# Layer norm of a feed-forward block: means and deviations taken by TensorE products with constant matrices, or by transposes and VectorE's statistics

## The chip, the cores and the metric

The kernel runs on one core of one Trainium2 chip. The metric is the device time of one execution in microseconds (us). Five engines work at once, each through its own list of instructions in order, and wait for each other through semaphores: TensorE (PE; its weight loads are listed as PEld), VectorE (DVE), ScalarE (ACT), GpSimd (POOL) and SyncE (SP).

## What is computed

Sixteen sequences of 128 tokens, 128 features each, first get a gated cross-attention, then two layers of windowed self-attention with a gated feed-forward block. What the change touches is the norm ahead of each feed-forward block:

```python
x = x + o @ wo
h = shift_token(x)
mu = h.mean(-1, keepdims=True)
var = h.var(-1, keepdims=True)
h = (h - mu) / jnp.sqrt(var + 1e-05) * lg + lb
h = h @ w1 + b1
a, g = jnp.split(h, 2, axis=-1)
h = a * jax.nn.gelu(g, approximate=False)
x = x + h @ w2 + b2
```

`lg` and `lb` have one value per feature; `w1` is 128 x 682, `w2` is 341 x 128. All data is float32.

## The kernel before

**Items and groups.** An item is one sequence in one layer: 32 items, 16 per layer. Attention is done item by item, the feed-forward block for groups of four items (`GB = 4`), so there are 8 groups (G = 0 to 7), four per layer. `xs` holds the residual stream transposed: features on the partitions, tokens along the free dimension, with the token shift built into its layout. `hn` holds the normed tokens of four groups in the same layout; `stg` and `ot` stage the output.

**Order.** Every engine runs a hand-written loop `pipeline(step, first, end)` over steps n. In step n each engine does the stages that are due, each for its own item: `at(5)` is item n+5 (query projection), `at(4)` is item n+4 (row transposes), `at(3)` scores and maxima, `at(2)` values and inverses, `at(1)` transposed weights, `at(0)` attention and output projection. `in_step(n, k)` gives the group G that is due k steps after its first item's step n = 4G. Nothing is scheduled dynamically: the order of the code is the order on the engine. One step of TensorE is, in this order: `attend` (L697), `project_q` (L423), `out_proj` (L704), `weights_T` (L645), `project_k` and `project_v` (L423), `scores_` (L672), `rows_T` (L645). Every fourth step the feed-forward matmuls of a group (`hidden` L586 and L587, `back` L621) stand between them. The last two items and the last two groups (6 and 7) are written out in `tail_step`. The engines' loops run shifted against each other: VectorE is still in step 4G+3 when TensorE is in step 4G+4.

**The norm of a group.** TensorE multiplies `xs` by `cen`, which is the identity minus 1/128 everywhere (`deviation`, L714, one 512-column product). ScalarE squares the result (`dev_square`, L951), VectorE copies it to `hn` (`dev_out`, L1191). TensorE multiplies the squares by `ones`, filled with 1/128 (`variance`, L730), so that every partition holds the variance of every token. ScalarE takes the logarithm and the exponential (`dev_rstd`, L955 and L959), and GpSimd multiplies `hn` by that (`normed_h`, L367). One PSUM bank, `FB`, serves the deviation, the variance, and later the products of `back`. In the tail the last group's norm is `tail_deviation` (L721), `tail_variance` (L726), `tail_rstd`. Earlier, GpSimd scales the first feed-forward weights by `lg` (`scaled_w1`, L324).

**What stands beside it.** The cross-attention works on four groups g of four sequences; its stages (`tokens_T` L481, `x_scores`, `values`, `out_T` L542, `residual` L1124, `add_bias` L336 and others) are placed by `x_at(n, k)` in the steps up to n = 6. `unread(k)` (L407) issues k matmuls whose results nobody reads. `out_T(3)` uses the bank `FB` in step 5 and `final_T(0)` and `final_T(1)` (L738, the output's transposes) use it in steps 25 and 29: those are the steps n = 4G+5 of the groups 0, 5 and 6, and they wait for `lnl_done` so that the bank has been read.

Of the kernel before, what the change touches and what calls it, by code (L numbers as in the profile page):

```python
# [36 lines left out]
DEPTH = 2  # L37
# [32 lines left out]
def build(nc, x, ctx_768, pack, small, tabs, wqkv, wo, w1, w2, out):  # L70
    ctx = ExitStack()
    with ctx:
# [15 lines left out]
        class Carve:  # L88
# [23 lines left out]
        cen = sb("cen", [128, 128])  # L112
        epst = sb("epst", [128, 1])
# [49 lines left out]
        dsq, lnl, rstd = (sb(n, [D, GB * N]) for n in ("dsq", "lnl", "rstd"))  # L163
# [47 lines left out]
        dev_ps, d2_ready, dv_out, var_ps, lnl_done, rstd_ready, hn_ready = (  # L211
            sem(n) for n in ("dev_ps", "d2_ready", "dv_out", "var_ps", "lnl_done", "rstd_ready", "hn_ready"))
        cen_ok = sem("cen_ok")
# [73 lines left out]
        def _(pool):  # L287
# [32 lines left out]
            def scaled_w1():  # L320
                pool.wait_ge(ld_w1, 16)
                pool.wait_ge(ld_small, 16)
# [39 lines left out]
            def normed_h(G):  # L362

                pool.wait_ge(dv_out, G + 1)
                pool.wait_ge(rstd_ready, G + 1)
                h = hn[:, G % NG * GB:(G % NG + 1) * GB, :].rearrange("p b n -> p (b n)")
                T(h, h, rstd[:], ALU.mult).then_inc(hn_ready, 1)  # L367

            def step(n, at, on):
# [10 lines left out]
                if n == -8:  # L380
                    context_in(2)
                    normed(2)
                    context_in(3)
                    normed(3)
                    scaled_w1()
                if (G := group_at(n, 7)) is not None:
                    normed_h(G)
# [13 lines left out]
        def _(pe):  # L401
# [107 lines left out]
            def x_scores(g):  # L509
# [6 lines left out]
                if g == 0:  # L516
                    unread(10)
# [38 lines left out]

            def constants_out():
                pe.wait_ge(set_out, 4)
                pe.wait_ge(bob_sum, 1)
                pe.wait_ge(ld_wqkv[0], 16)  # L560
# [6 lines left out]
            def hidden(G, c, n):  # L567
# [56 lines left out]
            def tail_rows(G):  # L624
# [3 lines left out]
                pe.wait_ge(lnl_done, GROUPS)  # L628
# [78 lines left out]
            def deviation(G):  # L707
                g = G % NG
                pe.wait_ge(x_upd, 2 * GB * (G + 1))
                if G > 0:  # L710
                    pe.wait_ge(f_upd, 2 * G + 2)
                else:
                    pe.wait_ge(x_res, NG * GB)
                mm(quad(ps[:, FB, :]), cen[:], xs[:, g * GB:(g + 1) * GB, 0:N], start=True, stop=True).then_inc(dev_ps, 1)  # L714

            def tail_deviation(G):

                g = G % NG
                pe.wait_ge(x_upd, 2 * GB * (G + 1))
                pe.wait_ge(ot_ready, NG - 2)  # L720
                mm(quad(ps[:, FB, :]), cen[:], xs[:, g * GB:(g + 1) * GB, 0:N], start=True, stop=True).then_inc(dev_ps, 1)  # L721

            def tail_variance(G):

                pe.wait_ge(d2_ready, G + 1)
                mm(ps[:, OB, :], ones[:], dsq[:], start=True, stop=True).then_inc(var_ps, 1)  # L726

            def variance(G):
                pe.wait_ge(dv_out, G + 1)
                mm(ps[:, FB, :], ones[:], dsq[:], start=True, stop=True).then_inc(var_ps, 1)  # L730
# [10 lines left out]
            def step(n, at, on):  # L741
# [16 lines left out]
                if (G := in_step(n, 4, GROUPS - 1)) is not None:  # L758
                    deviation(G)
# [22 lines left out]
                if (G := in_step(n, 4, GROUPS - 1)) is not None:  # L782
                    variance(G)
# [11 lines left out]
            def tail_step(n, at, on):  # L795
# [8 lines left out]
                else:  # L804
# [27 lines left out]
        def _(act):  # L832
# [116 lines left out]
            def dev_square(G):  # L949
                act.wait_ge(dev_ps, G + 1)  # L950
                A(dsq[:], ps[:, FB, :], ACT.Square).then_inc(d2_ready, 1)  # L951

            def dev_rstd(G):
                act.wait_ge(var_ps, G + 1)
                A(lnl[:], ps[:, FB, :], ACT.Ln, bias=epst[:]).then_inc(lnl_done, 1)  # L955
                act.wait_ge(lnl_done, G + 1)
# [10 lines left out]

            def tail_rstd(G):
                act.wait_ge(var_ps, G + 1)
                A(lnl[:], ps[:, OB, :], ACT.Ln, bias=epst[:]).then_inc(lnl_done, 1)  # L970
                act.wait_ge(lnl_done, G + 1)
                act.wait_ge(hn_ready, G)
                A(rstd[:], lnl[:], ACT.Exp, scale=-0.5).then_inc(rstd_ready, 1)

            def step(n, at, on):
# [21 lines left out]
                if (G := in_step(n, 5, GROUPS - 1)) is not None:  # L997
                    dev_rstd(G)
# [12 lines left out]
                if (G := in_step(n, 4, GROUPS - 1)) is not None:  # L1011
# [327 lines left out]
```

## Time and profile before

| what | value |
|---|---|
| device time, median of 3 runs (lowest to highest) | 381.65 us (381.0 to 381.99) |
| span of the profiled execution, first to last instruction | 380.0 us |
| mean granted TensorE clock | 0.982 of full speed |
| TensorE busy (matmuls) | 357.8 us, 94% |
| ScalarE busy | 317.9 us, 84% |
| VectorE busy | 285.1 us, 75% |
| GpSimd busy | 220.2 us, 58% |

The profiled execution has its span only; the device times of the three runs lie 1.0 to 2.0 us above it. Busy shares are averages over the span. The stretch from group to group in the middle of the run repeats every 38.9 us; the cross-attention at the start, and the tail, have limits of their own.

### The profile page before, as it was taken

How to read it: one execution, taken by the hardware profiler on the slowest of the kernel's cores; microseconds unless marked ns; L12 is line 12 of the kernel's file. 1: busy time of each engine (PE TensorE's matmuls, PEld its weight loads, DVE VectorE, ACT ScalarE, POOL GpSimd, SP SyncE). 2: the span in 40 equal slices, each digit the busy share in tenths (PEclk: the TensorE clock that was granted, in tenths of full speed). 3: DMA queues.
4: the chain of work that ended last, by engine and by line, in shares of the span. 5: the costliest groups of instructions: out<-in, count | busy, mean ns of one | idle time of the engine just before them, and what ended most of it. 6: DMA issues, size and time to landing. Idle time of an engine off the chain costs nothing.

```text
span 380.0 us, 8962 instructions
## 1 busy us (share of the span) xinstructions
PE 357.8 (94%) x3014; PEld 233.0 (61%) x3014; DVE 285.1 (75%) x1098; ACT 317.9 (84%) x914; POOL 220.2 (58%) x232
## 2 busy tenths in 40 slices
PE   6987699998999999999999999999999999998896
PEld 5875375676765466656665565657665666475554
DVE  3666897997999579777987697869785978574343
ACT  3356488999989899989999899989998999799561
POOL 1576748667758466755776477737682778164110
PEclk9699898999999999999999999999999999999999
DMA  7900000000000000000000000000000000000001
GB/s 238 346 16 1 2 1 1 2 3 3 2 2 2 2 0 2 3 0 2 2 3 1 2 3 1 2 1 3 2 2 0 3 2 0 29 3 0 29 0 57
DMA packets 2546, 7.30 MB, mean 19 GB/s; under 512 B 413, under 2 KB 653, under 8 KB 2501
## 3 DMA queue, kind: packets, MB, share of 16 engines
q1 hardware_dynamic: 1701, 4.41, 3.4%
q10 hardware_dynamic: 720, 1.99, 1.6%
q8 instruction: 25, 0.41, 0.5%
q0 software_dynamic: 80, 0.33, 0.3%
q14 instruction: 20, 0.16, 0.1%
HBM read 5.68 MB, written 1.05 MB: 18 GB/s over the span
## 4 chain that ended last, share of the span: by engine, by line
PE 63%; ACT 21%; DVE 3%; POOL 2%; issue 2%; DVEq 0%; ACTq 0%; POOLq 0%
PE ps L423 18%; ACT pp L928 7%; PE ps L645 7%; PE ps L704 7%; PE ps L672 6%; PE ps L697 5%; PE ps L586 5%; PE ps L621 4%; PE ps L587 4%; ACT rT L942 2%; ACT vv L947 2%; PE ps L714 2%; ACT oT L938 2%; ACT sqr L847 2%; ACT pT L933 2%
## 5 line engine op out<-in xcount | busy, mean ns | idle before, releaser
L423 PE MATMUL ps<-wqkv_raw,xs 128*128 128x512 f32 x192 | 101.7, 632 | 4.0 <-DVE sn L1156 4.0
L928 ACT ACTIVATE pp<-pp,nm 128x128 f32<-128x128 f32 x256 | 99.1, 394 | 0.0
L348 POOL TENSOR_TENSOR cs<-cs,sn 128x512 f32<-128x512 f32 x64 | 81.5, 1274 | 8.2 <-DVE sn L1156 7.6
L341 POOL TENSOR_TENSOR pp<-pp,pri 128x512 f32<-128x512 f32 x64 | 66.5, 1039 | 20.6 <-DVE pri L1179 19.9
L1172 DVE CUSTOM_DVE_ANT_0 pp<-ps,tb,rr 128x128 f32<-128x128 f32 x256 | 74.4, 348 | 0.6
L1153 DVE TENSOR_TENSOR cs<-ps,ctab 128x512 f32<-128x512 f32 x64 | 44.0, 688 | 13.8 <-ACT sqr L847 13.5
L360 POOL TENSOR_SCALAR ssc<-ss 128x16 f32<-128x16 f32 x32 | 7.8, 244 | 79.9 <-DVE ss L1164 79.9
L928 ACT ACTIVATION_READ_ACCUMULATOR pp<-pp,nm 128x1 f32 x256 | 49.6, 194 | 0.0
L423 PEld LDWEIGHTS ps<-wqkv_raw,xs 128*128 128x128 f32 x192 | 31.4, 191 | 29.2 <-issue 23.1
L672 PEld LDWEIGHTS ps<-rT 64*128 64x128 f32 x512 | 31.8, 191 | 23.4 <-issue 23.4
L1164 DVE TENSOR_REDUCE ss<-sqr 128x16 f32<-128x1024 f32 x32 | 38.5, 1203 | 10.1 <-ACT sqr L847 9.9
L704 PEld LDWEIGHTS ps<-oT,wo_raw 128*128 128x128 f32 x256 | 32.7, 192 | 21.0 <-ACT oT L938 12.8
L1156 DVE TENSOR_TENSOR sn<-ps,stab 128x512 f32<-128x512 f32 x64 | 43.6, 681 | 0.0
L847 ACT ACTIVATE sqr<-ps 128x512 f32<-128x512 f32 x64 | 37.7, 589 | 4.4 <-PE ps L423 4.2
L704 PE MATMUL ps<-oT,wo_raw 128*128 128x128 f32 x256 | 34.8, 279 | 4.6 <-ACT oT L938 4.5
L672 PE MATMUL ps<-rT 64*128 64x128 f32 x512 | 37.9, 288 | 0.7 <-ACT pT L933 0.7
L355 POOL TENSOR_TENSOR cs<-cs,rr 128x512 f32<-128x512 f32 x32 | 33.3, 1042 | 7.8 <-ACT rr L856 6.4
L933 ACT ACTIVATE pT<-ps 128x1024 f32<-128x1024 f32 x32 | 32.4, 1014 | 4.2 <-PE ps L645 4.2
L697 PE MATMUL ps<-pT,vv 128*64 128x128 f32 x512 | 35.0, 279 | 0.0
L942 ACT ACTIVATE rT<-ps 128x1024 f32<-128x1024 f32 x32 | 32.4, 1014 | 2.8 <-PE ps L645 2.8
L1200 DVE SCALAR_TENSOR_TENSOR uu<-ps,b_all,gl 128x512 f32<-128x512 f32 (+1 forms) x24 | 17.9, 749 | 19.9 <-ACT gl L966 19.9
L697 PEld LDWEIGHTS ps<-pT,vv 128*64 128x64 f32 x512 | 27.3, 137 | 3.1 <-issue 0.9
(143 smaller groups left out, 587.7 us busy)
## 6 DMA issues: line engine op xcount, KB each, us to landing
wqkv_raw<-in_wqkv_dram SPq DMA_DIRECT2D x2, 768.0 KB, 15.5
out_dram<-shared SPq DMA_DIRECT2D x4, 256.0 KB, 2.3
w_raw<-in_w_dram ACTq DMA_DIRECT2D x1, 682.0 KB, 8.6
xt<-in_x_dram SPq DMA_DIRECT2D x2, 256.0 KB, 7.0
wo_raw<-in_wo_dram ACTq DMA_DIRECT2D x1, 512.0 KB, 10.9
xt<-in_x_dram SPq DMA_DIRECT2D x1, 512.0 KB, 12.1
w_raw<-in_w_dram ACTq DMA_DIRECT2D x1, 384.0 KB, 14.2
ct<-in_ctx_dram SPq DMA_DIRECT2D x2, 180.0 KB, 7.8
```

Of the source, the lines that this page charges most:

```text
L341: T(pp[m.j][:, a, :, :], pp[m.j][:, a, :, :], pri[m.j][:, a * 4:a * 4 + 4].unsqueeze(2).to_broadcast([128, PAIRS, 128]), ALU.mult).then_in ...
L348: T(cs[m.j][:, part], cs[m.j][:, part], sn[m.j][:, part], ALU.add).then_inc((aq_done, ak_done)[s], 1)
L423: mm(ps[:, bank, :], xs[:, m.b, 0:N], wqkv_raw[:, m.layer, part * INNER:(part + 1) * INNER], start=True, stop=True).then_inc((q_ps, k_ps, ...
L672: last = mm(ps[:, SA + a, c * 128:(c + 1) * 128], rT[m.j][r, c, :], rT[m.j][r, PAIRS + c, :], start=True, stop=True)
L697: last = mm(ps[a * 64:a * 64 + 64, OB, c * 128:(c + 1) * 128], vv[m.j][:, h * DH:(h + 1) * DH], pT[m.j][:, a * PAIRS + c, :], start=True, ...
L704: last = mm(ps[:, OB, Y], wo_raw[:, m.layer, c, :], oT[m.j][:, c, :], start=(c == 0), stop=(c == PAIRS - 1))
L847: A(sqr[m.j][:, s * INNER:(s + 1) * INNER], ps[:, s, :], ACT.Square).then_inc((sqq_done, sqk_done)[s], 1)
L928: A(pp[m.j][:, a, c, :], pp[m.j][:, a, c, :], ACT.Exp, bias=nm[m.j][:, a * 4 + c:a * 4 + c + 1], scale=-1.0, accum_out=psum_[m.j][:, a * 4 ...
L933: A(pT[m.j][:].rearrange("p c (a n) -> p a c n", n=64), ps[:, SA:SA + 2, :].rearrange("p a (c n) -> p a c n", n=64), ACT.Copy).then_inc(pt ...
L1153: V.tensor_tensor(heads(cs[m.j], s), ps[:, QB + s, :].rearrange("p (h d) -> p h d", d=DH), ctab[:, m.layer, s, :].unsqueeze(1).to_broadcas ...
L1156: V.tensor_tensor(sn[m.j][:, part].rearrange("p (h u e) -> p h u e", u=2, e=32), turned, stab[:, m.layer, s, :].rearrange("p (u e) -> p u ...
L1172: last = V.tensor_tensor_reduce(out=pp[m.j][:, a, c, :], in0=ps[:, SA + a, c * 128:(c + 1) * 128], in1=msk[:], scale=rr[m.j][:, h:h + 1], ...
```

## The change

The group's norm is built from other pieces. TensorE transposes the four sequences of `xs` (`tokens_of_h`: four 128x128 transposes into `FB`, tokens on the partitions). VectorE takes statistics of each token from PSUM (`h_statistics`: four `bn_stats`, a marker write, four `bn_aggr`). ScalarE turns the variances, a 128x4 tile, into reciprocal deviations (`h_rstd`). TensorE transposes each of the four columns, read with a step of zero as a 128x128 tile (`rstd_rows`), which puts the value of each token on every partition of `FB`. VectorE multiplies that by `xs` into `hn` (`h_scaled`). The mean is not subtracted from the tokens any more: `w1` is multiplied by a centring matrix with `lg` folded in, once at the start (`scaled_centre` on VectorE, four matmuls `centred_w1` on TensorE in place of eight of ten `unread` products, four copies `w1_out` on ScalarE); `scaled_w1` and `normed_h` leave GpSimd. The waits on `lnl_done` of `out_T(3)` and `final_T` become waits on `hn_ready`, so on `h_scaled`.

```diff
-            def scaled_w1():
-                for l in range(DEPTH):
-                    T(w1g[:, l, :], w1_raw[:, l, :], lgb[:, 0, l:l + 1].to_broadcast([D, 2 * HID]), ALU.mult).then_inc(layer_w1, 1)
...
-                T(h, h, rstd[:], ALU.mult).then_inc(hn_ready, 1)
...
                 if g == 0:
-                    unread(10)
+                    centred_w1()
+                    unread(2)
...
                 if g == NG - 1:
-                    pe.wait_ge(lnl_done, 1)
+                    pe.wait_ge(hn_ready, 1)
...
+                for l in range(DEPTH):
+                    for s in range(2):
+                        mm(ps[:, (SA, SB, TQ, TK)[2 * l + s], 0:HID], cen_g[:, l, :], w1_raw[:, l, s * HID:(s + 1) * HID],
+                           start=True, stop=True).then_inc(w1_ps, 1)
...
+                for i in range(GB):
+                    last = tr(ps[:, FB, i * N:(i + 1) * N], xs[:, g * GB + i, 0:N], idn)
+                last.then_inc(hT_ps, 1)
+
+            def rstd_rows(G):
+
+                pe.wait_ge(rh_ready, G + 1)
+                for i in range(GB):
+                    last = tr(ps[:, FB, i * N:(i + 1) * N], rh[:, i:i + 1].to_broadcast([N, D]), idn)
+                last.then_inc(rT_row_ps, 1)
...
                 if g < NG - 1:
-                    pe.wait_ge(lnl_done, NG + g + 2)
+                    pe.wait_ge(hn_ready, NG + g + 2)
...
                 if (G := in_step(n, 4, GROUPS - 1)) is not None:
-                    deviation(G)
+                    tokens_of_h(G)
+                if (G := in_step(n, 5, GROUPS - 1)) is not None:
+                    rstd_rows(G)
...
-                if (G := in_step(n, 4, GROUPS - 1)) is not None:
-                    variance(G)
...
+            def h_rstd(G):
+                act.wait_ge(h_moments, GB * G + GB)
+                A(lnh[:], hmv[:, :, 1], ACT.Ln, bias=epst[:]).then_inc(h_ln, 1)
+                act.wait_ge(h_ln, G + 1)
                 if G > 0:
-                    act.wait_ge(hn_ready, G)
-                A(rstd[:], lnl[:], ACT.Exp, scale=-0.5).then_inc(rstd_ready, 1)
+                    act.wait_ge(rT_row_ps, G)
+                A(rh[:], lnh[:], ACT.Exp, scale=-0.5).then_inc(rh_ready, 1)
...
-            def dev_out(G):
+            def h_statistics(G):
+
+                dve.wait_ge(hT_ps, G + 1)
+                for i in range(GB):
+                    V.bn_stats(hst[:, i, :], ps[:, FB, i * N:(i + 1) * N]).then_inc(h_stats, 1)
+                apart(V, h_stats, GB * G + GB, 6)
+                for i in range(GB):
+                    V.bn_aggr(hmv[:, i, :], hst[:, i, :]).then_inc(h_moments, 1)
+
+            def h_scaled(G):
+
                 g = G % NG
-                dve.wait_ge(d2_ready, G + 1)
-                V.tensor_copy(hn[:, g * GB:(g + 1) * GB, :].rearrange("p b n -> p (b n)"), ps[:, FB, :]).then_inc(dv_out, 1)
+                dve.wait_ge(rT_row_ps, G + 1)
+                V.tensor_tensor(hn[:, g * GB:(g + 1) * GB, :], quad(ps[:, FB, :]), xs[:, g * GB:(g + 1) * GB, 0:N],
+                                ALU.mult).then_inc(hn_ready, 1)
...
                 if on(2):
                     inverse(at(2), 1)
+                if (G := in_step(n, 5, GROUPS - 1)) is not None:
+                    h_scaled(G)
...
                 if (G := in_step(n, 3, GROUPS - 1)) is not None:
-                    dev_out(G)
+                    h_statistics(G)
```

On TensorE, two steps of a group in the middle of the run (n = 4G+4 and 4G+5) stand so before the change; L714 is the deviation and L730 the variance:

```order
L697 MATMUL ps<-pT,vv 64x128 x8
L423 MATMUL ps<-wqkv_raw,xs 128x512
L714 MATMUL ps<-xs,cen 128x512
L704 MATMUL ps<-oT,wo_raw 128x128 x4
L645 MATMUL ps<-pk_,pp 128x64 x16
L423 MATMUL ps<-wqkv_raw,xs 128x512 x2
L730 MATMUL ps<-dsq,ones 128x512
L672 MATMUL ps<-rT 128x128 x8
L645 MATMUL ps<-pk_,cs 128x64 x16
L697 MATMUL ps<-pT,vv 64x128 x8
L423 MATMUL ps<-wqkv_raw,xs 128x512
L704 MATMUL ps<-oT,wo_raw 128x128 x4
```

And so in the changed kernel, whose line numbers differ (L409 is the projection, L703 the output projection); L717 is `tokens_of_h` and L724 `rstd_rows`:

```order
L696 MATMUL ps<-pT,vv 64x128 x8
L409 MATMUL ps<-wqkv_raw,xs 128x512
L717 MATMUL ps<-pk_,xs 128x128 x4
L703 MATMUL ps<-oT,wo_raw 128x128 x4
L644 MATMUL ps<-pk_,pp 128x64 x16
L409 MATMUL ps<-wqkv_raw,xs 128x512 x2
L671 MATMUL ps<-rT 128x128 x8
L644 MATMUL ps<-pk_,cs 128x64 x16
L696 MATMUL ps<-pT,vv 64x128 x8
L409 MATMUL ps<-wqkv_raw,xs 128x512
L724 MATMUL ps<-pk_,rh 128x128 x4
L703 MATMUL ps<-oT,wo_raw 128x128 x4
```

The second piece has moved from ahead of the scores in step 4G+4 to ahead of the output projection in step 4G+5.

On VectorE, the end of step 4G+3 and the start of the next one before the change; L1191 is the copy to `hn`, L1186 adds an item's attention output to `xs`:

```order
L1153 TENSOR_TENSOR cs<-ps,ctab 128x512
L1156 TENSOR_TENSOR sn<-ps,stab 128x512
L1191 COPY hn<-ps 128x512
L1153 TENSOR_TENSOR cs<-ps,ctab 128x512
L1156 TENSOR_TENSOR sn<-ps,stab 128x512
L1186 TENSOR_TENSOR xs<-ps,xs 64x128 x2
L1179 RECIPROCAL pri<-psum 128x4
L1164 TENSOR_REDUCE ss<-sqr 128x16
```

In the changed kernel the same place is this, with the statistics where the copy was:

```order
L1150 TENSOR_TENSOR cs<-ps,ctab 128x512
L1153 TENSOR_TENSOR sn<-ps,stab 128x512
L1189 BN_STATS hst<-ps 128x6 x4
L261 MEMSET mark_v 128x1
L1192 BN_AGGR hmv<-hst 128x2 x4
L1150 TENSOR_TENSOR cs<-ps,ctab 128x512
L1153 TENSOR_TENSOR sn<-ps,stab 128x512
L1183 TENSOR_TENSOR xs<-ps,xs 64x128 x2
```

Two steps on, in VectorE's step 4G+5, the product stands between the reciprocal and the sums of squares, where nothing of the norm stood:

```order
L1150 TENSOR_TENSOR cs<-ps,ctab 128x512
L1153 TENSOR_TENSOR sn<-ps,stab 128x512
L1183 TENSOR_TENSOR xs<-ps,xs 64x128 x2
L1176 RECIPROCAL pri<-psum 128x4
L1198 TENSOR_TENSOR hn<-ps,xs 128x512
L1161 TENSOR_REDUCE ss<-sqr 128x16
```

`h_scaled` therefore follows the addition of item 4G+5's attention output, which waits for that item's output projection.

## Rows read from the trace of the kernel before

**Rows 1.** Busy time of each engine in one group's stretch: start:end, then us and count.

```profile
224.77:263.70 38.93, 38.57 (x335) 23.70 (x335) 30.96 (x115) 36.22 (x105) 24.56 (x26) 1.00 0.01 2
```

**Rows 2.** Timeline of TensorE, group 3: start us, us, engine, line; idle before it in brackets.

```profile
224.61 1.02 PE L714 MATMUL ps<-xs,cen 128*128 128x512 f32 x2
225.46 1.05 PE L704 MATMUL ps<-oT,wo_raw 128*128 128x128 f32 x8
...
228.91 1.02 PE L730 MATMUL ps<-dsq,ones 128*128 128x512 f32 x2
229.87 1.16 PE L672 MATMUL ps<-rT 64*128 64x128 f32 x16
...
233.93 1.16 PE L704 MATMUL ps<-oT,wo_raw 128*128 128x128 f32 x8 [0.33 <-ACT oT L938]
...
235.66 1.98 PE L423 MATMUL ps<-wqkv_raw,xs 128*128 128x512 f32 x4
```

**Rows 3.** Timeline of TensorE, step 25: the output's four transposes and the scores.

```profile
315.33 0.60 PE L738 MATMUL ps<-pk_,shared 128*128 128x128 f32 x4
315.87 1.16 PE L672 MATMUL ps<-rT 64*128 64x128 f32 x16
```

**Rows 4.** Timeline of ScalarE, group 3: square, logarithm, then the next transposes' copy.

```profile
226.09 0.59 ACT L951 ACTIVATE dsq<-ps 128x512 f32<-128x512 f32 x1
...
231.15 0.67 ACT L955 ACTIVATE lnl<-ps,epst 128x512 f32<-128x512 f32 x1
...
232.38 1.00 ACT L942 ACTIVATE rT<-ps 128x1024 f32<-128x1024 f32 x1
```

**Rows 5.** Timeline of ScalarE: the logarithm of a 128x4 tile in the cross-attention.

```profile
112.71 0.29 ACT L913 ACTIVATE lnv<-mv,epst 128x4 f32<-128x4 f32 x1
```

**Rows 6.** Timeline of VectorE, group 3: the copy, the next piece, a later key rotation.

```profile
226.71 0.69 DVE L1191 COPY hn<-ps 128x512 f32<-128x512 f32 x1 [0.55 <-ACT dsq L951]
227.32 0.68 DVE L1153 TENSOR_TENSOR cs<-ps,ctab 128x512 f32<-128x512 f32 x1
...
234.12 0.69 DVE L1156 TENSOR_TENSOR sn<-ps,stab 128x512 f32<-128x512 f32 x1
```

**Rows 7.** Timeline of VectorE, step 4: first of four `bn_stats`; what follows the `bn_aggr`.

```profile
109.77 0.29 DVE L1130 BATCH_NORM_STATS2 bst<-xt 128x6 f32<-128x128 f32 x1
...
110.97 0.58 DVE L1186 TENSOR_TENSOR xs<-ps,xs 64x128 f32<-64x128 f32 x2
```

**Rows 8.** Timeline around `out_T(3)`, step 5, and VectorE in step 25.

```profile
119.47 0.60 PE L542 MATMUL ps<-pk_,shared 128*128 128x128 f32 x4
120.29 1.19 DVE L1164 TENSOR_REDUCE ss<-sqr 128x16 f32<-128x1024 f32 x1
124.21 1.10 PE L586 MATMUL ps<-hn,w1g 128*128 128x512 f32 x2 [0.47 <-ACT rT L942]
...
315.70 1.20 DVE L1164 TENSOR_REDUCE ss<-sqr 128x16 f32<-128x1024 f32 x1
```

**Rows 9.** Timeline of the prologue around GpSimd's scaling of `w1`.

```profile
35.40 2.60 POOL L324 TENSOR_TENSOR w1g<-w_raw,sm 128x682 f32<-128x682 f32 x2
36.66 1.21 DVE L1164 TENSOR_REDUCE ss<-sqr 128x16 f32<-128x1024 f32 x1
39.31 1.13 DVE L1124 SCALAR_TENSOR_TENSOR xt<-ps,xrt,xt 128x128 f32<-128x128 f32 x4 [1.44 <-POOL xt L336]
```

**Rows 10.** Timeline of the prologue where the centring's matmuls and copies are added.

```profile
21.39 0.63 PE L481 MATMUL ps<-pk_,shared 128*128 128x128 f32 x4 [0.75 <-ACT shared L902]
...
25.35 0.75 ACT L881 ACTIVATE shared<-ps,pk_ 96x480 f32<-96x480 f32 x1 [1.66 <-PE ps L488]
```

**Rows 11.** Busy time in a stretch, as in Rows 1; the granted clock is third from the end.

```profile
44.00:46.00 2.00, 2.00 (x18) 1.44 (x18) 2.00 (x4) 1.67 (x4) 0.87 (x3) 0.50 0.00 0
```

**Rows 12.** Timeline of the tail: VectorE's two gates, TensorE's first output rows.

```profile
361.04 1.41 DVE L1200 SCALAR_TENSOR_TENSOR uu<-ps,b_all,gl 128x512 f32<-128x512 f32 x2
...
363.94 1.13 PE L630 MATMUL ps<-pk_,shared 128*128 128x128 f32 x8
```

More of the change, by code:

```diff
@@ L162, in build @@
         oT = sb2("oT", [128, PAIRS, N])
-        dsq, lnl, rstd = (sb(n, [D, GB * N]) for n in ("dsq", "lnl", "rstd"))
+        hst, hmv = sb("hst", [N, GB, 6]), sb("hmv", [N, GB, 2])
+        lnh, rh = sb("lnh", [N, GB]), sb("rh", [N, GB])
         gl = sb("gl", [128, 3, 512])
@@ L705, in out_proj, with tokens_of_h @@
                 last.then_inc(y_ps, 1)
-            def deviation(G):
+            def tokens_of_h(G):
                 g = G % NG
                 pe.wait_ge(x_upd, 2 * GB * (G + 1))
-                if G > 0:
+                if G == 0:
+                    pe.wait_ge(x_res, NG * GB)
+                elif G < GROUPS - 1:
                     pe.wait_ge(f_upd, 2 * G + 2)
                 else:
[L713 to L730, printed above, removed]
+                    pe.wait_ge(ot_ready, NG - 2)
+                for i in range(GB):
[6 more added lines that the diff above has]
+                last.then_inc(rT_row_ps, 1)
             def final_T(g):
@@ L947, in v_rows, with w1_out @@
                 A(vv[m.j][:], ps[:, TQ, :], ACT.Copy).then_inc(v_ready, 1)
[L949 to L956, printed above, removed]
-                if G > 0:
-                    act.wait_ge(hn_ready, G)
-                A(rstd[:], lnl[:], ACT.Exp, scale=-0.5).then_inc(rstd_ready, 1)
+            def h_rstd(G):
+                act.wait_ge(h_moments, GB * G + GB)
+                A(lnh[:], hmv[:, :, 1], ACT.Ln, bias=epst[:]).then_inc(h_ln, 1)
+                act.wait_ge(h_ln, G + 1)
+                if G > 0:
+                    act.wait_ge(rT_row_ps, G)
+                A(rh[:], lnh[:], ACT.Exp, scale=-0.5).then_inc(rh_ready, 1)
+            def w1_out(l):
+                for s in range(2):
+                    act.wait_ge(w1_ps, 2 * l + s + 1)
+                    A(w1g[:, l, s * HID:(s + 1) * HID], ps[:, (SA, SB, TQ, TK)[2 * l + s], 0:HID], ACT.Copy).then_inc(layer_w1, 1)
             def chunk(G, c):
@@ L986, in step @@
                     context_affine(g)
+                if n == -7:
+                    w1_out(1)
                 if on(4):
@@ L1010, in step @@
                     weights(at(2), 1)
-                if (G := in_step(n, 4, GROUPS - 1)) is not None:
-                    dev_square(G)
                 if (g := x_at(n, 11)) is not None:
@@ L1085, in constants, with scaled_centre @@
                 V.tensor_copy(ub[:], ps[0:DC + 1, TK, 0:1]).then_inc(set_out, 1)
+            def scaled_centre():
+                dve.wait_ge(ld_small, 16)
+                for l in range(DEPTH):
+                    V.tensor_scalar(cen_g[:, l, :], cen[:], lgb[:, 0, l:l + 1], None, ALU.mult).then_inc(cen_ready, 1)
             def ffn_constants():
@@ L1281, in _ @@
             gate(G, 1)
-            dev_out(G + 1)
+            h_statistics(G + 1)
             unshifted(G + 1)
+            h_scaled(G + 1)
             gate(G, 2)
```

45 lines of the change are left out of this document (20 added, 25 removed).

## The prediction

> **What bounds the kernel now.** I read the busy times by stage first. In the repeating stretch from one deviation to the next, 38.93 us, TensorE's matmuls fill 38.57 us, ScalarE 36.22, VectorE 30.96, GpSimd 24.56 [rows 1]. The first number says that TensorE issues almost without a gap; so what counts there is what TensorE is given to do, and any wait that appears in its list. Four groups (1 to 4) run like this one. Second I read TensorE's timeline inside a group. The only idle time that it names is 0.33 us, ahead of the output projection of step 4G+5, and ScalarE's copy oT ends it [rows 2]. Third, ScalarE's timeline says why that copy is late: logarithm and exponential of a 512-wide tile stand ahead of it and of rT, and take from 231.15 to 232.38, 1.23 us [rows 4]. Last I read the prologue, the steps in which the cross-attention uses the bank FB, and the tail, because the change touches each of them and none is limited as the middle is.
>
> **TensorE's pieces.** The deviation takes 0.85 us of TensorE's order (224.61 to 225.46), the variance 0.96 (228.91 to 229.87) [rows 2]. In their place stand two sets of four 128x128 transposes. The trace has such a set, the output's, ahead of the same scores as the variance: 315.33 to 315.87, 0.54 us [rows 3]. Ahead of an output projection, as both new sets stand, it should be a little less, as the deviation is against the variance; I take 0.5. So TensorE gets 0.85 + 0.96 - 2 x 0.5 = 0.8 us per group less. What the trace does not have is a transpose of a column read with step zero. From below the bound is 0.43 (0.54 less the 0.11 by which the place differs), from above the output projection's four ordinary 128-column products, 1.05 [rows 2]. The operand is again one 128x128 tile, so 0.54 is the nearest row.
>
> The Trainium skill, in "Perfetto Trace Analysis", section "Matmuls", says that larger matmuls are more efficient than smaller ones. By that rule eight small instructions in place of two of 512 columns would lose; [rows 3] against [rows 2] says the contrary for transposes, 0.54 against 0.96 with the same neighbour, and by the rule the sum below would have no gain on TensorE.
>
> **ScalarE's pieces.** The square (0.59 us) goes, and the 1.23 us become a logarithm and an exponential of 128x4; the cross-attention's logarithm of that size takes 0.29 [rows 5], so I take at most 0.58 for the two. That is 0.65 us less directly ahead of rT and oT. The work before them also starts some 0.4 us earlier, since TensorE's values arrive earlier by the 0.35 saved at the deviation. So oT comes about 1.05 to 1.2 us earlier, TensorE comes to the output projection 0.8 earlier, and the 0.33 us of idle time go. **The middle groups gain 1.1 us each, 4.4 us for groups 1 to 4.**
>
> **VectorE's pieces.** The copy takes 0.61 us of VectorE's order (226.71 to 227.32) and stands behind a wait of 0.55 for the square [rows 6]. Four `bn_stats`, the marker and four `bn_aggr` in the cross-attention take 109.77 to 110.97, 1.20 us [rows 7]; those read SBUF, the new ones PSUM. Bounds: 1.20 from below; from above eight instructions at 0.29 [rows 7] without overlap, 2.3. I take 1.35, near the one row. TensorE's transposes end before 225.5, VectorE is free at 226.16 (226.71 - 0.55), so the 0.55 of waiting goes, and the next piece starts at about 227.5 instead of 227.32. Being 0.2 us late is covered: VectorE later waits for the scores, which come over 1 us earlier. The next that could be late is the key rotation, which ended at 234.8 [rows 6] and frees the bank for TensorE's key projection at 235.66 [rows 2], now wanted at about 234.6. I take no stall; with 2.3 us for the statistics it would be some 0.5 us per group. The product `h_scaled` is a PSUM-and-SBUF operation of 512 columns like L1153, 0.61 us from start to start; in a middle group it lies in front of the sums of squares while TensorE is busy with scores, and `hidden` wants `hn` only behind the next attention, so I cost it at nothing there.
>
> **Where the new wait bites.** `h_scaled` stands late on VectorE, and `out_T(3)` and `final_T` now wait for it. Its place is that of L1164. In step 25 that is 315.70, so it would end at 316.3, and L738 stood at 315.33 [rows 3, 8]. VectorE too runs about 1.1 us earlier by then, so `final_T(0)` starts at about 315.2 instead of 314.2: group 5 keeps 0.2 of its 1.1. What queues behind it on TensorE is the scores and all later work. In step 5, L1164 starts at 120.29 and L542 at 119.47 [rows 8]. VectorE is fuller there, with the cross-attention's last statistics in the same steps; I let it be 0.6 later, so `out_T(3)` moves to 120.29 + 0.6 + 0.61 = 121.5, a loss of 2.0. Of that some 0.8 comes back, the 0.47 us that `hidden` waited at 124.21 for ScalarE [rows 8] and smaller gaps. **Group 0 loses 1.2** (between 0 and 2.0). In step 29 TensorE waits for ScalarE's chain anyway, so `final_T(1)` finds `h_scaled` done, and group 6 gains its 1.1.
>
> **The tail.** VectorE's two gates end at 361.04 + 1.41 = 362.45 [rows 12] and the last statistics stand behind them. Then 1.35 for these, 0.58 on ScalarE, 0.54 for the transposes: 364.9, where L630 used to start at 363.94. **A loss of 1.0 us**. TensorE, whose list there is 0.35 + 0.96 shorter, is ready at 362.6 and waits for the columns until 364.4, some 2 us; from there to the end TensorE's order is unchanged.
>
> **The prologue.** GpSimd's 2.60 us for `w1` (35.40 to 38.0) delay `add_bias`, and VectorE's residual L1124 waits 1.44 us for that [rows 9]. Without them L1124 is held by VectorE's own sums of squares, until 36.66 + 1.21 = 37.87: **1.4 us earlier**, and TensorE's queue behind the rotations follows. What is added in return I cost at nothing. Four products of 341 columns are 341/512 of the deviation's 0.85 each, 2.3 us, for eight products of 128 columns, 1.7; the 0.6 lie in TensorE's 0.75 us of idle time before 21.39. Of the four copies on ScalarE (under 0.59 each, the square's time for 512 columns) two go into the 1.66 us before 25.35 [rows 10], two behind. Without cover it would be 0.6 and 1.2 us.
>
> **The sum.** -1.4 (prologue) + 1.2 (group 0) - 4.4 (groups 1 to 4) - 0.2 (group 5) - 1.1 (group 6) + 1.0 (tail) = -4.9 us. The profiled span is 380.0, so 375.1; the runs' median, 381.65, is 1.65 above the span, and the same difference gives 376.7 us.
>
> **Rivals.** *TensorE's small pieces cost like products.* If a set costs 1.05 instead of 0.5, fourteen sets in the loop add 7.7 us; about 2 hide in the waits of group 0, group 5 and the tail. That is -4.9 + 5.7, or 382.5 us: slower. It decides from about 0.85 us per set. Against it stands 0.54 [rows 3]; for it only that no row has the column with step zero. This is the time that the rule of "Perfetto Trace Analysis" on matmul sizes, in the Trainium skill, would give.
>
> *VectorE becomes what TensorE waits for.* At 2.3 us for the statistics: 0.5 in each of four groups, and 0.95 each in group 0, group 5 and the tail: +4.9, or 381.6 us, no change. It begins at about 1.8 us. For it speaks that the reads come from PSUM; against it, that L1153 reads PSUM and takes 0.6 us for four times the columns [rows 6].
>
> *The gain is larger.* Group 0 loses nothing (-1.2), step 25 keeps 0.9 more, and the clock stays up in the prologue. There TensorE ran at 0.50 of its full clock, 1.2 instead of 2.4 GHz, from 44 to 46 us [rows 11], after a long wait for the chain that now shortens; 2 us of work at that level are 1 us at the full one. That gives -4.9 - 1.2 - 0.9 - 1.0 = -8.0, or 373.6 us.
>
> *The tail's idle time costs clock.* The same level for 2 to 3 us of work behind the 2 us of waiting adds 1 to 1.5: 378 us, inside the forecast. The Trainium skill, "TensorE: Matmul & The Clock Gate", Part 1, describes the half clock as the default that sustained activity lifts; by that the tail's wait is the place to look, and the prologue's gain the other.
>
> **How the numbers follow.** A difference under 0.3%, 1.15 us, can't be told from none here. Forecast, the tail's clock included: 0.70. Larger gain: 0.10. VectorE: 0.11, of which 0.09 end within 0.3% and 0.02 slower. Costly transposes: 0.09, slower. So faster 0.80, same 0.09, slower 0.11. The range reaches half into the larger gain and half into VectorE's case: 373.3 to 380.2 us.
>
> **What would show it.** Right: a group's stretch of about 37.8 us with no idle time before L703 in step 4G+5; a set of transposes at about 0.5 us from its start to the next piece; statistics at 1.2 to 1.5 us; the residual of the second cross-attention group 1.4 us earlier; a TensorE wait for VectorE of about 2 us at `out_T(3)`, 1 us at `final_T(0)`, and 2 us ahead of `tail_rows` of group 6. Wrong: a wait for the key rotation in every group; transposes near 1 us; 0.50 of the clock in the tail; no shift at the residual of the second cross-attention group.

## The result and the profile after

| | before | after |
|---|---|---|
| device time, median (lowest to highest) | 381.32 us (379.83 to 381.99, 4 runs) | 377.03 us (376.60 to 377.62, 4 runs) |
| ratio, 95% interval | | 0.9895 (0.9862 to 0.9928) |
| profiled execution, span | 380.0 us | 374.8 us |
| granted TensorE clock, mean | 0.982 | 0.986 |
| TensorE, ScalarE, VectorE, GpSimd busy | 357.8, 317.9, 285.1, 220.2 us | 350.3, 309.1, 293.6, 207.6 us |

1.05% faster, the interval well clear of no change. Ratios here and below leave out runs more than 1.5% above the fastest of their kernel, which concerns two of experiment 11's six. The total hides two large errors of the prediction, of opposite sign. To find them I cut both traces at the same pieces of TensorE's order and subtracted:

| stretch on TensorE, from one start to the next | before | after | difference | predicted |
|---|---|---|---|---|
| span's start to `tokens_T(1)` | 21.39 | 19.93 | -1.46 | none |
| to the bias products | 31.79 | 29.69 | -2.10 | -1.4 |
| to group 0's deviation or `tokens_of_h(0)` | 52.99 | 51.85 | -1.14 | none |
| to `hidden(0)` | 18.04 | 22.89 | **+4.85** | +1.2 |
| to group 1's deviation or tokens | 22.55 | 22.14 | -0.41 | in the +1.2 |
| groups 1 to 4 | 155.70 | 150.77 | -4.93 | -4.4 |
| group 5 | 36.97 | 37.10 | +0.13 | -0.2 |
| group 6 up to `final_T(1)` | 10.36 | 9.63 | -0.73 | -1.1 |
| to the tail's first `tail_back` | 15.11 | 15.70 | +0.59 | +1.0 |
| to the end | 15.10 | 15.10 | 0 | 0 |

**The middle.** The busy row of one group (columns as in [rows 1], which it answers to):

```profile
221.89:259.58 37.69, 37.66 (x339) 23.80 (x338) 31.97 (x126) 34.91 (x105) 23.28 (x25) 1.00 0.01 2
```

1.24 us less than before, TensorE still full. TensorE's timeline of group 3, answering to [rows 2]:

```profile
221.89 0.60 PE L717 MATMUL ps<-pk_,xs 128*128 128x128 f32 x4
222.32 1.06 PE L703 MATMUL ps<-oT,wo_raw 128*128 128x128 f32 x8
...
229.44 0.60 PE L724 MATMUL ps<-pk_,rh 128*128 128x128 f32 x4
229.99 1.16 PE L703 MATMUL ps<-oT,wo_raw 128*128 128x128 f32 x8
231.07 0.71 PE L644 MATMUL ps<-pk_,pp 64*128 64x64 f32 x16
```

From start to start, four transposes of tokens take 0.43 us, four of the step-zero column 0.55. No bracket stands at the output projection any more, where 0.33 us stood before. ScalarE's timeline there, answering to [rows 4], where the two functions of 512 columns took 1.23 us to the start of rT:

```profile
228.01 0.29 ACT L946 ACTIVATE lnh<-hmv,epst 128x4 f32<-128x4 f32 x1
228.33 0.21 ACT L950 ACTIVATE rh<-lnh 128x4 f32<-128x4 f32 x1
228.44 1.01 ACT L937 ACTIVATE rT<-ps 128x1024 f32<-128x1024 f32 x1
229.34 0.59 ACT L933 ACTIVATE oT<-ps 128x512 f32<-128x512 f32 x1
```

Now they take 0.43.

**Group 0.** VectorE's timeline in steps 4 and 5, and TensorE's from the same place ([rows 8] had `out_T(3)` at 119.47, without a wait):

```profile
112.04 2.92 DVE L1138 TENSOR_SCALAR shared<-xt,mv,r 128x128 f32<-128x128 f32 x4
114.88 0.68 DVE L1150 TENSOR_TENSOR cs<-ps,ctab 128x512 f32<-128x512 f32 x1
115.48 0.68 DVE L1153 TENSOR_TENSOR sn<-ps,stab 128x512 f32<-128x512 f32 x1
116.08 0.60 DVE L1183 TENSOR_TENSOR xs<-ps,xs 64x128 f32<-64x128 f32 x2
116.71 0.18 DVE L1176 RECIPROCAL pri<-psum 128x4 f32<-128x4 f32 x1
116.92 0.69 DVE L1198 TENSOR_TENSOR hn<-ps,xs 128x512 f32<-128x512 f32 x1
```

```profile
112.17 1.98 PE L409 MATMUL ps<-wqkv_raw,xs 128*128 128x512 f32 x4 [0.26 <-DVE sn L1153]
117.75 1.08 PE L529 MATMUL ps<-pk_,shared 128*128 128x128 f32 x4 [3.60 <-DVE hn L1198]
118.77 2.08 PE L671 MATMUL ps<-rT 64*128 64x128 f32 x16
120.64 1.06 PE L644 MATMUL ps<-pk_,cs 64*128 64x64 f32 x16
121.63 1.84 PE L696 MATMUL ps<-pT,vv 128*64 128x128 f32 x16
```

`stack_in`, then the next item's query rotation, then the attention's residual stand in front of `h_scaled`, and TensorE waits 3.60 us for it. Then the same pieces take nearly twice their time in the middle (scores 2.08 for 1.16): the granted clock, third number from the end, is at the lower level, 1.2 instead of 2.4 GHz:

```profile
119.00:121.00 2.00, 2.00 (x24) 2.00 (x26) 0.00 (x1) 1.06 (x2) 1.06 (x2) 0.50 0.00 0
121.00:123.00 2.00, 2.00 (x28) 1.88 (x26) 2.00 (x16) 1.02 (x1) 0.62 (x1) 0.50 0.00 0
```

**Group 5 and the tail.** TensorE's two other new waits, as rows of its timeline:

```profile
310.25 0.63 PE L733 MATMUL ps<-pk_,shared 128*128 128x128 f32 x4 [1.16 <-DVE hn L1198]
...
358.32 0.65 PE L724 MATMUL ps<-pk_,rh 128*128 128x128 f32 x4 [1.88 <-ACT rh L950]
358.81 1.06 PE L629 MATMUL ps<-pk_,shared 128*128 128x128 f32 x8
```

### The profile page after: what moved, and what is told of

Read it like the earlier page. It is cut to its first block, busy times and chain, and to the rows that moved or that the text cites. A ratio compares the mean times of both kernels' runs of the same rounds, so it can differ in the third digit from the quotient of the medians.

```text
span 374.8 us, 9057 instructions
## 1 busy us (share of the span) xinstructions
PE 350.3 (93%) x3038; PEld 233.7 (62%) x3038; DVE 293.6 (78%) x1172; ACT 309.1 (82%) x910; POOL 207.6 (55%) x222
## 3 DMA queue, kind: packets, MB, share of 16 engines
HBM read 5.68 MB, written 1.05 MB: 18 GB/s over the span
## 4 chain that ended last, share of the span: by engine, by line
PE 60%; DVE 15%; ACT 10%; issue 3%; DVEq 0%; ACTq 0%
PE ps L409 16%; PE ps L671 7%; PE ps L644 7%; PE ps L703 6%; PE ps L696 6%; PE ps L584 5%; ACT pp L923 4%; PE ps L585 4%; PE ps L619 4%; DVE pp L1169 3%; DVE cs L1150 2%; DVE sn L1153 2%; DVE ss L1161 1%; PE ps L636 1%; ACT sqr L842 1%
## 5 line engine op out<-in xcount | busy, mean ns | idle before, releaser
L409 PE MATMUL ps<-wqkv_raw,xs 128*128 128x512 f32 x192 | 100.3, 623 | 2.8 <-DVE sn L1153 2.7
L409 PEld LDWEIGHTS ps<-wqkv_raw,xs 128*128 128x128 f32 x192 | 31.0, 189 | 28.0 <-issue 23.3
L703 PEld LDWEIGHTS ps<-oT,wo_raw 128*128 128x128 f32 x256 | 32.1, 191 | 10.7 <-issue 5.3
L703 PE MATMUL ps<-oT,wo_raw 128*128 128x128 f32 x256 | 34.9, 279 | 1.3 <-ACT oT L933 1.0
L696 PE MATMUL ps<-pT,vv 128*64 128x128 f32 x512 | 35.8, 283 | 0.1
```

The source lines that it names most:

```text
L409: mm(ps[:, bank, :], xs[:, m.b, 0:N], wqkv_raw[:, m.layer, part * INNER:(part + 1) * INNER], start=True, stop=True).then_inc((q_ps, k_ps, ...
L696: last = mm(ps[a * 64:a * 64 + 64, OB, c * 128:(c + 1) * 128], vv[m.j][:, h * DH:(h + 1) * DH], pT[m.j][:, a * PAIRS + c, :], start=True, ...
L703: last = mm(ps[:, OB, Y], wo_raw[:, m.layer, c, :], oT[m.j][:, c, :], start=(c == 0), stop=(c == PAIRS - 1))
```

## The experiments

Each is timed against the kernel before; each edits the changed kernel, except experiment 4. The timed medians carry about 0.3% of uncertainty, and one execution of the same code can differ from another by 1%, so what a single edit does is read from the stretches of the table above, which repeat to some 0.02 us (0.06 over four groups) wherever the code and the clock are the same.

**1. `h_scaled` earlier on VectorE.**

```diff
-                if (G := in_step(n, 5, GROUPS - 1)) is not None:
-                    h_scaled(G)
...
                     turns(at(5), 1)
+                if (G := in_step(n, 4, GROUPS - 1)) is not None:
+                    h_scaled(G)
```

> The changed kernel with VectorE's product h_scaled moved from behind inverse in step 4G+5 to behind the key rotation of step 4G+4. Theory (the product's late place on VectorE is what out_T(3) and final_T(0) wait for, and the half clock behind out_T(3) follows from that wait): in group 0 the product lies in front of stack_in, so out_T(3) starts about 2.2 us earlier, after 1.4 us of waiting instead of 3.60; final_T(0) does not wait (1.16 now); up to 2.5 us of half clock behind out_T(3) come back. Sum -3.4 to -5.9 us against the changed kernel: 371.1 to 373.6 us. In groups 1 to 4 the product lies in VectorE's 0.72 us of idle time before the next query rotation, no change. Rival (the wait only moves: behind it TensorE waits for stack_in, ScalarE's rotated rows or the key rotation): under 1 us, 376 to 377 us. Second rival (VectorE now waits for the transposed column in every group and rotations come late): +0.3 us in each of groups 1 to 4, 377 us or more.

372.05 us, ratio 0.9774 (0.9749 to 0.9799). TensorE in step 5:

```profile
115.81 0.66 PE L529 MATMUL ps<-pk_,shared 128*128 128x128 f32 x4 [1.08 <-DVE shared L1138]
116.40 1.16 PE L671 MATMUL ps<-rT 64*128 64x128 f32 x16
```

The wait fell from 3.60 to 1.08 us, and what is left is for `stack_in`. The work behind it is at its full speed. `tokens_of_h(0)` to `hidden(0)` is 17.92 instead of 22.89 us: 2.52 of the 4.97 are the wait, the rest is the clock. `final_T(0)` doesn't wait (group 5 is 1.33 us shorter up to it), and the middle groups stay at 37.70. The theory holds.

**2. The tail's statistics ahead of the gates.**

```diff
             unshifted(G)
+            h_statistics(G + 1)
             gate(G, 0)
             gate(G, 1)
-            h_statistics(G + 1)
```

> The changed kernel with h_statistics of the last group moved ahead of the two gates of group 6 on VectorE in the tail. Theory (the tail's loss is VectorE's gates, 1.33 us, in front of the last statistics): statistics at 355.1 instead of 356.4, ScalarE's logarithm 1.3 us earlier, TensorE's wait before the transposed column 0.5 to 0.6 us instead of 1.88, 1.3 us less to the end: 375.7 us. Rival (ScalarE's table load or the gates, now later, are waited for instead): tail_back of group 6 waits for the gates, gain under 0.3 us: 376.7 to 377 us.

376.96 us, 0.9906 (0.9873 to 0.9938): by the median it can't be told from the changed kernel. In the trace `final_T(1)` to the first `tail_back` is 14.49 instead of 15.70 us, and the rest to the end is unchanged. The 1.21 us are the theory's, too small for these medians. The wait ahead of the transposed column, 1.88 us before, is this:

```profile
356.90 0.65 PE L724 MATMUL ps<-pk_,rh 128*128 128x128 f32 x4 [0.67 <-ACT rh L950]
```

Group 0 has the changed kernel's order here, and its wait, but took 21.96 us to `hidden(0)` instead of 22.89: the half clock behind the wait lasted less long in this execution.

**3. Both together.**

> Both edits together: h_scaled behind the key rotation of step 4G+4, and the last statistics ahead of the tail's gates. If they are independent, as the two waits lie 240 us apart, the gains add: -4.7 to -7.2 us against the changed kernel, 369.8 to 372.3 us. If only the tail's is real, 375.7; if neither, 377.

372.02 us, 0.9755 (0.9722 to 0.9789), by the median not to be told from experiment 1. Both stretches have their gain (17.91 and 14.67 us), but the profiled execution lost 2.6 us in another place, the prologue: 54.46 us from the bias products to `tokens_of_h(0)`, against 51.85 in the changed kernel, whose code is the same up to there. TensorE's rows there, of this kernel and then of the changed one:

```profile
51.34 2.80 PE L540 MATMUL ps<-sm,w_raw 128*128 128x1 f32 x24
54.00 3.76 PE L409 MATMUL ps<-wqkv_raw,xs 128*128 128x512 f32 x4
57.69 2.08 PE L671 MATMUL ps<-rT 64*128 64x128 f32 x16
```

```profile
49.62 2.46 PE L540 MATMUL ps<-sm,w_raw 128*128 128x1 f32 x24
52.17 1.95 PE L409 MATMUL ps<-wqkv_raw,xs 128*128 128x512 f32 x4
54.06 1.16 PE L671 MATMUL ps<-rT 64*128 64x128 f32 x16
```

So one order of instructions has either level of the clock there (0.50 from 54 to 60 us here, 1.00 in the changed kernel). It also began `tokens_T(1)` at 21.64, as late as the kernel before. With the changed kernel's order up to there, `tokens_T(1)` begins between 19.93 and 21.92 us in eleven profiles. The -1.46 and the -1.14 of the table lie within what executions of one order differ by, and are not counted as the change's.

**4. The kernel before, with GpSimd's scaling of `w1` out of the way.**

```diff
                     normed(3)
-                    scaled_w1()
+                if n in (2, 3):
+                    scaled_w1(n - 2)
```

> The kernel before, with GpSimd's two scalings of w1 (2.60 us together) moved from step -8, in front of add_bias, into its idle time of 2.07 and 2.17 us in steps 2 and 3. Nothing else is changed: no centred weights, no transposes. Theory (GpSimd's work in front of add_bias is the prologue's gain): the second group's residual comes 1.4 to 1.5 us earlier, and with it everything behind it; if the half clock at 42 to 46 and 56 to 60 us goes too, up to 3 us. So -1.4 to -3 us against the kernel before: 378.3 to 380 us. Rival (the prologue's gain is the earlier start of TensorE's first transposes at 19.93 instead of 21.39 us, or a clock that differs from run to run): no change, 381.3 us, within 0.3%.

379.21 us, 0.9949 (0.9925 to 0.9973). `tokens_T(1)` to the second group's residual takes 16.41 us, as in every kernel without that scaling, against 17.92 before: 1.51 us are GpSimd's. VectorE's rows, answering to [rows 9]:

```profile
35.35 1.22 DVE L1164 TENSOR_REDUCE ss<-sqr 128x16 f32<-128x1024 f32 x1
36.49 1.12 DVE L1124 SCALAR_TENSOR_TENSOR xt<-ps,xrt,xt 128x128 f32<-128x128 f32 x4
```

Another 0.59 us go between the residual and the bias products (13.28 instead of 13.87), where the kernel before had the half clock behind a wait of 3.5 us. Together they are the table's -2.10. The 0.59 are the clock's, and come less surely with the change than the 1.51: of twelve profiles without the scaling eleven are free of them, but experiment 5's has 13.88 there, at the half clock from 42 to 44 us. From `x_scores(0)` to `tokens_T(1)`, where the centring's four products stand in the changed kernel, it is 4.12 us before and after: they cost nothing.

**5. Logarithm and exponential wide again.**

```diff
-                A(lnh[:], hmv[:, :, 1], ACT.Ln, ...
+                A(lnh[:], hmv[:, :, 1].unsqueeze(2).to_broadcast([N, GB, 128]), ACT.Ln, ...
```

> The changed kernel with ScalarE's logarithm and exponential of h_rstd taken over 128x512 again (each value repeated 128 times), so that ScalarE has its 1.2 us back in step 4G+5, and nothing else is changed. Theory (a part of the middle gain, 0.33 us of 1.23 in each group, is the copy oT that comes earlier because these two are small): oT comes 0.65 to 0.7 us later, the output projection of step 4G+5 waits 0.3 to 0.7 us for it again, a group takes 38.0 to 38.4 us instead of 37.69; with groups 0, 5 and the tail 2 to 5 us more, 379 to 382 us. Rival (TensorE's shorter list alone makes the gain, and ScalarE's chain has slack): 37.7 us a group, no wait there, and only the tail's 0.7 us: 377.7 us.

384.92 us, 1.0104 (1.0066 to 1.0141), slower than before. A group takes 38.55 us: all of ScalarE's 0.85 us more (1.28 instead of 0.43) arrives on TensorE, more than I expected (38.0 to 38.4 us a group, 379 to 382 in all). Of the 8.8 us between this profile and the changed kernel's, though, 2.7 lie ahead of `tokens_of_h(0)`, where the two have the same order.

```profile
235.41 1.16 PE L703 MATMUL ps<-oT,wo_raw 128*128 128x128 f32 x8 [0.75 <-ACT oT L933]
```

**6. The column's transposes twice.**

```diff
-                for i in range(GB):
+                for i in (*range(GB), *range(GB)):
                     last = tr(ps[:, FB, i * N:(i + 1) * N], rh[:, i:i + 1].to_broadcast([N, D]), idn)
```

> The changed kernel with the four transposes of rstd_rows issued twice in each group (the second set writes the same values). Theory (TensorE issues without a gap in the middle groups, and a set costs 0.43 to 0.55 us of its order): a group takes 38.1 to 38.25 us, and with group 0 (whose wait covers it) and the tail 2.2 to 2.9 us more in all: 379.2 to 379.9 us. Rival (a set of step-zero columns costs like four products, 1.05): 38.7 us a group, 382 to 383 us. Second rival (ScalarE or VectorE sets the pace in the middle groups): under 0.2 us a group, 377 to 378 us.

379.11 us, 0.9947 (0.9923 to 0.9971). A group takes 37.93 us, 0.24 more, between the two theories:

```profile
230.91 1.04 PE L724 MATMUL ps<-pk_,rh 128*128 128x128 f32 x8
231.79 1.06 PE L703 MATMUL ps<-oT,wo_raw 128*128 128x128 f32 x8
232.78 0.71 PE L644 MATMUL ps<-pk_,pp 64*128 64x64 f32 x16
```

Eight take 0.88, so a set is 0.44, as for ordinary tiles, and the projection behind them 0.99. In the changed kernel four took 0.55 and the projection 1.08. The difference of 0.11 + 0.09 us was a wait for oT, too short for the timeline to put in brackets: there oT ends at 229.93 (229.34 + 0.59) and the projection starts 0.06 us later, as it does in experiments 5 and 9. Here oT ends at 231.41, 0.38 ahead of the projection:

```profile
230.82 0.59 ACT L933 ACTIVATE oT<-ps 128x512 f32<-128x512 f32 x1
```

With experiment 5 this says that ScalarE's chain up to oT sets the pace of step 4G+5 in the changed kernel, by 0.2 us; behind that comes TensorE's own list.

**7. The wait in group 0 filled with work.**

```diff
             def out_T(g):
+                if g == NG - 1:
+                    pe.wait_ge(pt_ready, 7)
+                    for _ in range(14):
+                        mm(ps[:, SA, 0:128], ones[:], ones[:], start=True, stop=True)
```

> The changed kernel with 14 unused 128x128 products (as the prologue has them) on TensorE ahead of out_T(3), into a free bank, in its 3.60 us of waiting for h_scaled. The wait itself stays. Theory (the half clock behind out_T(3), 117 to 123 us, comes from TensorE standing idle there): out_T(3) starts at the same place after group 0's tokens_of_h, with a named wait of 0.3 to 0.6 us, and the work behind it runs at the full clock: hidden(0) 2.4 us earlier, 20.4 us behind tokens_of_h(0) instead of 22.9; 374.6 us. Rival (the clock there is the run's own and would be low with or without idle time, as in the prologue at 8 to 16 us): 22.9 us, half clock in 117 to 123 us, 377 us.

`tokens_of_h(0)` to `hidden(0)`: 20.43 us.

```profile
116.75 3.29 PE L527 MATMUL ps<-ones 128*128 128x128 f32 x28
120.52 0.63 PE L533 MATMUL ps<-pk_,shared 128*128 128x128 f32 x4 [0.49 <-DVE hn L1202]
121.08 1.16 PE L675 MATMUL ps<-rT 64*128 64x128 f32 x16
```

The wait for `h_scaled` ends where it did, and the scores take 1.16 instead of 2.08. So 2.46 us of group 0's loss are the clock, which idle time brought on. All five profiles that leave this wait unfilled (the changed kernel's and experiments 2, 5, 6 and 8, 3.20 to 3.61 us) have 0.50 behind it, and none of the five in which it is cut to 1.08 us. The size differs: by the same subtraction experiment 2's execution lost 1.53 us. The Trainium skill, "TensorE: Matmul & The Clock Gate", Part 1, calls the half clock the default and the full one something that sustained activity earns; this run agrees. The median, 376.25 us (0.9877, 0.9848 to 0.9905), shows a third of the gain; the profiled execution lost 2.6 us in the prologue as experiment 3's did.

**8. More statistics on VectorE.**

```diff
+                for k, i in enumerate((0, 1, 2, 3, 0)):
+                    V.bn_stats(hst2[:, G, k, :], ps[:, FB, i * N:(i + 1) * N])
```

> The changed kernel with five more bn_stats in h_statistics in front of its own four (into a buffer that nobody reads), so that the statistics take 1.21 + 5 x 0.23 = 2.35 us of VectorE's order instead of 1.21. Theory (VectorE has slack in the middle groups up to about 1.8 us of statistics, and beyond that the key rotation is late for TensorE's key projection): about 0.5 us a group, 38.2 us, and 1.1 us more at out_T(3), final_T(0) and in the tail each: 377 + 2 + 3.4 = 382.4 us. Rival (the slack is larger, the rotation still comes in time): 37.7 us a group, only the three places: 379 to 380.4 us.

384.21 us, 1.0079 (1.0050 to 1.0109). The statistics take 2.20 us, and groups 38.27 to 38.43, 0.6 us more than with 1.21. In group 3, from start to start, TensorE comes 0.26 us later from the output projection to `weights_T` (1.34 for 1.08) and 0.33 later from there to the key projection (0.98 for 0.65); the brackets name a part of each:

```profile
233.19 0.71 PE L645 MATMUL ps<-pk_,pp 64*128 64x64 f32 x16 [0.18 <-issue]
234.17 1.99 PE L410 MATMUL ps<-wqkv_raw,xs 128*128 128x512 f32 x4 [0.26 <-DVE sn L1154]
```

The second is the stall that the prediction's VectorE rival described. The first it did not have, and the row names no engine for it; together they are near its price. In the tail this kernel has the half clock as well, behind a wait of 2.87 us, which the expected 382.4 us left out:

```profile
364.00:366.00 2.00, 2.00 (x11) 2.00 (x11) 1.26 (x2) 0.61 (x1) 0.00 (x0) 0.50 0.00 0
```

**9. Both edits of 3, and the column behind the output projection** (`h_rstd` behind `heads_out` on ScalarE, and on TensorE:)

```diff
-                if (G := in_step(n, 5, GROUPS - 1)) is not None:
-                    rstd_rows(G)
                 if on(0):
                     out_proj(at(0))
+                if (G := in_step(n, 5, GROUPS - 1)) is not None:
+                    rstd_rows(G)
```

> The kernel with both edits (h_scaled early, tail's statistics early) and a third: ScalarE's logarithm and exponential of h_rstd behind its copy oT instead of in front of rT, and TensorE's rstd_rows behind the output projection instead of in front of it. Theory (ScalarE's chain to oT still ends some 0.2 us behind TensorE in step 4G+5 of the changed kernel, as the doubled transposes cost only 0.24 of their 0.43 us, so that the 0.43 us of logarithm and exponential in front of oT are worth 0.2 us a group and no more, since TensorE is the bound behind that): a group takes 37.45 to 37.55 us instead of 37.69, 0.7 to 1.2 us less in all than with two edits, 370.8 to 371.3 us. Rival (VectorE now waits for the later column ahead of the next rotation, or ScalarE's exponentials behind oT come late): 37.7 us or more, 372 us and over.

371.27 us, 0.9748 (0.9718 to 0.9778), not to be told from experiment 3. A group stays at 37.70, so the theory's 0.2 us did not come:

```profile
226.73 1.13 PE L409 MATMUL ps<-wqkv_raw,xs 128*128 128x512 f32 x2
227.80 1.16 PE L703 MATMUL ps<-oT,wo_raw 128*128 128x128 f32 x8
228.79 0.60 PE L724 MATMUL ps<-pk_,rh 128*128 128x128 f32 x4
229.32 0.71 PE L644 MATMUL ps<-pk_,pp 64*128 64x64 f32 x16
```

The projection starts 1.07 us behind the query projection, where another piece starts after 0.96: 0.11 is still for oT. The set takes 0.53 ahead of `weights_T`, 0.1 more than its 0.43. From L409 to L644 it is 2.59 us here and in the changed kernel.

**10. The prologue's bias products in four pieces.** Both edits of 3, and:

```diff
-                bias_products()
+                bias_products(0)
...
                     project_k(at(5), n)
+                if n == -2:
+                    bias_products(1)
```

and likewise a third piece behind `project_v` and a fourth behind `scores_`.

> The kernel with both edits, and the 24 one-column bias products of the prologue cut into four pieces of six, ahead of and behind the key projection, behind the value projection and behind the scores of step -2, instead of in one row of 2.5 us. Theory (the half clock that 5 of 10 profiled runs show there begins 1.5 to 3 us behind the first of these products, whatever the kernel, and comes from this row of tiny products): 1.00 throughout 48 to 62 us, 51.9 us or less from the first of them to tokens_of_h(0), never 53 to 54.5, and the median of the runs falls by about half of 1.1 to 2.6 us: 370.7 to 371.5 us, with runs closer together. Rival (that clock is the run's own): half clock behind them in about half the runs as now, 372 us.

377.64 us, 0.9884 (0.9842 to 0.9927): 5.6 us worse than without it. The forecast of the theory did not come. Five of the six runs lie from 376.3 to 378.07 us, one at 372.75.

```profile
51.62 0.66 PE L540 MATMUL ps<-sm,w_raw 128*128 128x1 f32 x6
54.17 2.05 PE L409 MATMUL ps<-wqkv_raw,xs 128*128 128x512 f32 x2 [1.90 <-DVE sn L1160]
56.01 1.14 PE L540 MATMUL ps<-sm,w_raw 128*128 128x1 f32 x6
```

The row of small products had covered a wait for VectorE's rotation. Uncovered, 1.90 us of idle time stand there, the granted clock is 0.50 from 54 to 66 us, and the stretch to `tokens_of_h(0)` takes 58.28 us. So this does not decide whether the unbroken row brings the half clock of experiment 3: the split put a wait in its place.

**11. All four edits.**

> All four edits: h_scaled early, the tail's statistics early, logarithm, exponential and rstd_rows behind oT and the output projection, bias products in four pieces. If each theory holds, the gains add: 369.6 to 370.6 us. If neither of the two new ones does, 372 us as with the first two edits.

377.71 us over all six runs, 0.9867 (0.9811 to 0.9923), by the same stretch (56.79 us). One of the six took 372.74.

**The best versions** are 1, 3 and 9, 372.05, 372.02 and 371.27 us, some 2.4% below the kernel before, and not to be told apart by their medians. Not tried: filling the prologue's waits.

## Why the prediction held, and where it did not

The time, 377.03 us, lies 0.3 us from the forecast. That closeness is luck: -4.70 us up to `tokens_of_h(0)` where -1.4 was predicted, and +4.44 in group 0 where +1.2 was, nearly cancel.

*The prologue, -1.4.* The mechanism is as described, and 1.51 us is its size (experiment 4). Beside it stand 0.59 us of half clock, which I had left to a rival. The other 2.60 us of the profiled pair lie within what two executions of one order differ by (experiment 3), and are no step of the prediction. Without them the traces differ by 2.6 us, not 5.2, about half of the forecast 4.9; the medians differ by 4.3, with an interval from 2.7 to 5.3, so a part of that may still be of this kind.

*Group 0, +1.2: this is the term that failed*, in two ways. "I let it be 0.6 later": counted from the group's first new piece, `out_T(3)` starts 2.98 us later than before (16.28 instead of 13.30), since `stack_in` stands late and a rotation and a residual follow it. I took the product's place from the row of before and shifted it, and did not add up what VectorE has to do in front of it. And I looked for the clock's loss in the tail, at 2 us of idle time, but not here; it is 2.46 us in this profile (experiment 7). Some 0.6 came back ahead of `hidden(0)` and 0.41 behind it, 1.0 where 0.8 was forecast.

*Groups 1 to 4, -1.1 each.* Measured -1.23, by the predicted chain to oT: 0.42 us earlier from the deviation (0.85 to 0.43) and 0.80 from logarithm and exponential (1.23 to 0.43) are 1.22. Both prices were a little high, 0.5 for a set and 0.58 for the functions. What sets the pace in the changed kernel is that chain on ScalarE, 0.2 us behind TensorE's shorter list (experiments 5 and 6). Of TensorE's 0.8 us less, little would have counted without it: with the wide functions back, a group is 0.38 us shorter than before (38.55 for 38.93).

*VectorE's statistics.* 1.21 us from PSUM, taken at 1.35; the SBUF ones took 1.20 [rows 7]. At 2.20 they are waited for in every group (experiment 8).

*Group 5, -0.2*, was +0.13: a wait of 1.16 us for the forecast 1.0. *Group 6 and tail*, -1.1 and +1.0: -0.73 and +0.59, together as predicted, with the wait of 1.88 us for VectorE's gates where "some 2 us" were forecast (experiment 2), and no half clock behind it (1.00 from 356 to 370 us).

*The rivals.* Transposes like products: 0.43 to 0.55 us a set, far from 0.85. The Trainium skill's rule in "Perfetto Trace Analysis", section "Matmuls", that larger matmuls are the more efficient, would have put eight of 128 columns behind two of 512; measured, four transposes take about half of what one such product took. Among products alone the trace agrees with it: the output projection's four of 128 columns take 0.99 us (experiment 6), the deviation's one of 512 took 0.85 [rows 2]. VectorE as the limit, and the tail's clock, did not happen at these sizes, and did in experiment 8.

## What to carry to other kernels

Where a piece moves to another engine, write out that engine's order in front of it for each kind of stage, the crowded one first, and look for an earlier place: here one moved product was worth as much as the change itself (5.0 us by the medians, against 4.3). Where TensorE will stand idle for microseconds, price the clock behind the wait as well as the wait. And cut two traces at the same pieces before believing a total, since two executions of equal code can differ by half of it.

## What the runs showed of the hardware

- The granted clock behind a wait: 0.50 after the 3.60 us in group 0 in the changed kernel (and 2.46 us lost; 1.53 in experiment 2), 1.00 with the same wait filled with products. In the prologue the same instructions had 1.00 in one execution and 0.50 in another, 2.6 us apart (54.46 and 51.85). In experiments 3, 4, 7 and 9 it fell while the row of one-column products ran, with no wait named there. Why one execution gets the one and not the other stays open; experiment 10 doesn't decide it, as its half clock stands behind a wait of 1.90 us.
- A transpose of a column read with step zero costs what a stored tile's does: 0.44 us for four (0.88 for eight).
- The same four transposes take 0.43 us ahead of a 128-row product and 0.53 ahead of 64-row ones.
- A wait of some 0.1 us on TensorE shows in no bracket; it showed only as rows of 0.55 and 1.08 us that are 0.44 and 0.99 with more work in front of them.
